# First message-passing layer: product and sum in one stage over gathered up-products, and the bond rows beside the order's tables

## The chip, the cores and the metric

The kernel runs on one core of a Trainium2 chip. The metric is the device time of one execution, in microseconds (us), from the first to the last instruction and what the launch adds around them. A core has five engines that run side by side and meet at semaphores: TensorE (PE in the profile; its weight loads are PEld), VectorE (DVE), ScalarE (ACT), GpSimd (POOL) and SyncE (SP, which here only issues DMAs). An engine's own queue of instructions is named with a q (PEq, DVEq).

## The reference

The network has four graph layers over 50000 nodes with 128 features and 50000 edges. Only the first layer is touched, and one projection of the last. What the first computes, for edges with sender, receiver, a 3-vector and a length:

```python
rhat = edge_vec / (norm(edge_vec) + 1e-12);  Y1 = sqrt(3) * rhat
h = silu(emb(edge_length) @ mlp_w0 + mlp_b0)          # 8 radial basis values -> 64
h = silu(h @ mlp_w1 + mlp_b1)                         # 64 -> 64
w = (h @ mlp_w2 + mlp_b2).reshape(-1, 4, 32)          # four gates of 32
xs = node_feats[:, :32] @ W_up0 / sqrt(32)            # "up": s of the node
xv = einsum('nmc,mk->nkc', node_feats[:, 32:].reshape(-1, 32, 3), W_up1) / sqrt(32)
ss, vv = xs[senders], xv[senders]
m0 = w[:, 0] * ss;           m1 = w[:, 1] * ss * Y1    # scalar, vector
m2 = w[:, 2] * vv;           m3 = w[:, 3] * (vv . Y1) / sqrt(3)
msg_s = segment_sum(concat(m0, m3), receivers);  msg_v = segment_sum(concat(m1, m2), receivers)
out = concat(msg_s @ W_out0, msg_v @ W_out1) / 8 / 16
x = layernorm(x + out)
```

The last layer needs `ea = edge_attr @ W_bond + b_bond` for every edge, in the order of the receivers (the "bond rows").

## The kernel before

Everything is laid out in G = 98 groups of 512 rows (W = 512 is J = 4 tiles of P = 128 rows; T = 392 tiles in all). The program is a row of stages, each a block in which every engine has its own code, with a barrier at its end. A stage's code is written as small parts, and `paced` (L89) sets their order on each engine: at step s of the loop the engine does each part in the order in which they are listed, for group s + lead. So a listed `(gate_part, 3)` works three groups ahead of `(sum_part, 0)`. Parts wait for each other by semaphores only.

The stages that the change touches stand between `count_and_rank`, which sorts the edges, and the first `norm_rows`:

- `order_tables` (L506) loads the sorted edge fields, computes the tables that say where the segments of a group lie (`rank`, `at`, `base`, `hop`, `first`, `off`; VectorE and TensorE in turns, L599 to L643), and then a table of places: for both orders (r and s) 98 groups, of which each is one comparison on VectorE (`picks`, L652) and four matmuls of one column (L571).
- `tensor_product_weights` (L1090) loads the first layer's weights and makes the basis and the unit vectors of all edges.
- `edge_products` (L1191): for each group it gathers 512 rows of x by sender on GpSimd (four indirect DMAs of 128 rows, L1236), transposes them on TensorE (L1381), multiplies by the up weights (L1361), transposes the basis values (L1375), runs the three matmuls of the small network (L1354, L1330, L1337), forms the messages on VectorE (`mix`, L1294 to L1313), transposes them (L1369), multiplies by the out weights (L1346), and stores 512 messages to memory.
- `load_weights` (L1388) loads the weights of the other layers.
- `segment_sum` (L661) with `messages` reads the messages back, sums them by receiver with a matmul against a 0/1 matrix (`equal`, L821; L901), adds the four tiles' sums into a ring of columns (`collect`, four additions of 128 columns, L855) and stores the strip of sums. Beside it `bond_rows` (L1456) gathers edge features (L1477), transposes them (L1515), multiplies by the bond weights (L1524) and stores them. Rows to be gathered lie in rings of SPAN = 7 groups.

## Time and profile before

| | |
|---|---|
| median of 3 runs | 10733.23 us (10729.47 to 10751.06) |
| the profiled execution, its own time | 10733.74 us |
| its span, first to last instruction | 10732.1 us |
| TensorE busy, share of the span | 79% |
| VectorE | 65% |
| ScalarE | 48% |
| GpSimd | 47% |
| mean granted TensorE clock | 0.895 |

Busy time is that of one execution, taken by the profiler. The shares are means over stages that have different limits, so the stages are read one by one below. In rows of the timeline the first number is the start in us, the second the length of the run of equal instructions, and what stands in brackets is how long the engine had sat idle and what ended that. A 128-column f32 matmul is issued as two matmul instructions (the transposes as one).

### The profile page before, as it was taken

How to read it: one execution, taken by the hardware profiler on the slowest of the kernel's cores; microseconds unless marked ns; L12 is line 12 of the kernel's file. 1: busy time of each engine (PE TensorE's matmuls, PEld its weight loads, DVE VectorE, ACT ScalarE, POOL GpSimd, SP SyncE). 2: the span in 40 equal slices, each digit the busy share in tenths (PEclk: the TensorE clock that was granted, in tenths of full speed). 3: DMA queues.
4: the chain of work that ended last, by engine and by line, in shares of the span. 5: the costliest groups of instructions: out<-in, count | busy, mean ns of one | idle time of the engine just before them, and what ended most of it. 6: DMA issues, size and time to landing. Idle time of an engine off the chain costs nothing. (4 is left out here: it accounts for less than half of the span.)

```text
span 10732.1 us, 221104 instructions
## 1 busy us (share of the span) xinstructions
PE 8490.8 (79%) x46692; PEld 6063.2 (56%) x46692; DVE 6939.4 (65%) x22074; ACT 5107.8 (48%) x13139; POOL 5020.4 (47%) x5910
## 2 busy tenths in 40 slices
PE   6899967996655876876788889559985599757997
PEld 1345436774444666765567778556545464455645
DVE  7999975444577556557788658457535583356738
ACT  0366623552135456455466559225542275324648
POOL 0277733555766743733766756770007600373003
PEclk9999977998878999989999889679997799878996
DMA  0000001224666777778887349456554575555648
GB/s 6 1 3 3 3 14 39 66 66 123 205 215 205 207 233 261 207 232 275 254 263 238 105 128 318 145 151 215 194 189 143 153 258 189 163 151 188 217 152 290
DMA packets 966036, 1735.16 MB, mean 162 GB/s; under 512 B 178237, under 2 KB 181378, under 8 KB 965418
## 3 DMA queue, kind: packets, MB, share of 16 engines
q1 hardware_dynamic: 827690, 1496.60, 42.1%
q0 software_dynamic: 137984, 234.70, 9.1%
q8 instruction: 109, 1.79, 0.1%
q14 instruction: 253, 2.07, 0.1%
HBM read 982.50 MB, written 748.13 MB: 161 GB/s over the span
## 5 line engine op out<-in xcount | busy, mean ns | idle before, releaser
L855 DVE TENSOR_TENSOR acc<-acc,part 128x128 f32 (+1 forms) x3136 | 954.7, 304 | 1439.7 <-issue 576.3
L751 POOL DMA_INDIRECT rows<-h,idx x1568 | 1554.1, 991 | 503.4 <-issue 467.4
L1829 POOL MEMSET power<- 128x2 f32 (+1 forms) x6 | 0.6, 100 | 2174.8 <-POOLq L2004 1107.9
L1603 PE MATMUL spread<-z,select 128*128 128x128 f32 x4704 | 685.7, 292 | 295.0 <-issue 162.7
L914 PE MATMUL in<-ident,rows 128*128 128x128 f32 x1176 | 265.7, 366 | 734.7 <-DMA rows<-h,idx 734.7
L1603 PEld LDWEIGHTS spread<-z,select 128*128 128x128 f32 x4704 | 606.1, 202 | 369.2 <-issue 212.7
L901 PE MATMUL part<-equal,rows 128*128 128x128 f32 x3136 | 486.0, 303 | 317.7 <-issue 113.4
L2052 ACT ACTIVATE wide_sb<-wide,affine 128x512 f32<-128x512 f32 x588 | 456.3, 778 | 571.2 <-PE wide L2082 511.4
L485 PE MATMUL look<-table,lo_t 128*128 128x392 f32 x1568 | 699.1, 527 | 6.8
L901 PEld LDWEIGHTS part<-equal,rows 128*128 128x128 f32 x3136 | 436.0, 211 | 441.7 <-issue 331.8
L1860 DVE BATCH_NORM_STATS2 stats<-y 128x512 f32 (+2 forms) x294 | 204.9, 697 | 714.1 <-PE y L2090 714.1
L261 POOL DMA_INDIRECT sorted_r<-out_rows,idx x392 | 383.4, 978 | 576.1 <-DVE idx L387 427.9
L1628 POOL TENSOR_TENSOR inverse<-spread,minus_half 128x4 f32<-128x4 f32 x392 | 465.0, 1186 | 374.6 <-DVE spread L1641 374.5
L1591 ACT COPY z<-z 128x512 f32<-128x512 f32 x784 | 455.9, 582 | 376.5 <-PE z L1583 371.6
L914 PEld LDWEIGHTS in<-ident,rows 128*128 128x128 f32 x1176 | 169.4, 181 | 805.7 <-issue 532.6
L1236 POOL DMA_INDIRECT rows<-in_x,idx x392 | 409.1, 1044 | 388.5 <-PE turn L1381 255.6
L1583 PE MATMUL z<-ident,level 128*128 128x128 f32 x3136 | 497.5, 284 | 99.0 <-ACT level L1564 67.2
L751 POOL DMA_INDIRECT rows<-sb,idx x392 | 383.1, 977 | 403.8 <-ACT idx L765 288.9
L2082 PE MATMUL wide<-z_t,w_gin 128*128 128x512 f32 x1176 | 559.5, 599 | 12.3 <-DMA z_t<-groups 12.3
L751 POOL DMA_INDIRECT rows<-sa,idx x392 | 380.7, 971 | 390.2 <-ACT idx L765 276.1
L411 ACT COPY table<-run 128x392 f32<-128x392 f32 x782 | 380.2, 486 | 368.7 <-PE run L488 368.7
L2090 PE MATMUL y<-wide_sb,w_gin 128*128 128x512 f32 x1176 | 553.1, 593 | 0.8 <-ACT wide_sb L2052 0.8
(356 smaller groups left out, 23862.9 us busy)
## 6 DMA issues: line engine op xcount, KB each, us to landing
near<-sum_r SPq DMA_DIRECT2D x686, 256.0 KB, 4.1
sum_r<-acc SPq DMA_DIRECT2D x392, 256.0 KB, 2.8
own<-self_q SPq DMA_DIRECT2D x294, 256.0 KB
sum_r<-sum_sb SPq DMA_DIRECT2D x294, 256.0 KB, 2.7
plus<-groups SPq DMA_DIRECT2D x294, 256.0 KB, 2.7
groups<-u_t SPq DMA_DIRECT2D x294, 256.0 KB
z_t<-groups SPq DMA_DIRECT2D x294, 256.0 KB
groups<-y_t SPq DMA_DIRECT2D x294, 256.0 KB
```

The costliest lines, as they stand in the source:

```text
L485: nc.tensor.matmul(look_ps[c][:, 0:T], lo_t[:, c, r, :], table[:, c, :], start=True, stop=False)
L751: nc.gpsimd.indirect_dma_start(rows[:, ring, j, :], None, table, bass.IndirectOffsetOnAxis(ap=idx[:, ring, j:j + 1], axis=0)).then_inc(cam ...
L855: nc.vector.tensor_tensor(to, to, of, ALU.add).then_inc(gathered, 1)
L901: last = nc.tensor.matmul(part_ps[par][0][:, j * P:(j + 1) * P], source_rows[:, held, j, :], equal[:, par, j, :], start=True, stop=True)
L914: last = nc.tensor.transpose(in_ps[par][:, j * P:(j + 1) * P], rows[:, ring, j, :], k["ident"][:, :])
L1583: t = nc.tensor.transpose(z_ps[slot % banks][:, j * P:(j + 1) * P], level[:, slot % 2, j, :], k["ident"][:, :])
L1591: nc.scalar.copy(z[:, slot % 2, :, :].rearrange("p j d -> p (j d)"), z_ps[slot % banks][:, :]).then_inc(z_down, 1)
L1603: t = nc.tensor.matmul(spread_ps[par][:, j * P:(j + 1) * P], of[:, par, j, :], by[:, par, j, :], start=True, stop=True)
L1628: nc.gpsimd.tensor_tensor(inverse[:, slot, :], spread[:, slot, :], minus_half[:, :], ALU.pow).then_inc(raised, 1)
L2052: nc.scalar.activation(wide_sb[:, par, h, :], wide_ps[par][h][:, :], ACT.Relu, bias=affine[:, h, 1:2], scale=affine[:, h, 0:1]).then_inc(w ...
L2082: nc.tensor.matmul(wide_ps[par][h][:, :], m["gin1"][:, layer, h * P:(h + 1) * P], z_t[:, slot, :], start=True, stop=True).then_inc(wide, 1)
L2090: t = nc.tensor.matmul(y_ps[par][:, :], m["gin2"][:, layer, h, :], wide_sb[:, par, h, :], start=h == 0, stop=h == 1)
```

## The change

- `load_weights` moves ahead of `order_tables`; it also clears, loads (4 DMAs) and scales the up weights, which the tensor-product weights no longer hold.
- `order_tables` takes two companions. `bond_rows` runs there instead of beside the first sum, with one PSUM bank for each of its two products instead of two, and with the copies that VectorE did now on ScalarE. `table_rows` is new: for each group it loads 512 rows of x in order (a plain DMA), transposes them, multiplies them by the up weights and stores them as table h. The tables' own TensorE work (`tables`) is done at step 16 of the loop, and the places of group g (both orders together, 8 matmuls of one column) come at step g + 16 (`LEAD`), ahead of the companions' work of that step. A further table `rel_r` is made.
- `tensor_product_weights` makes weights in blocks, so that one matmul serves two tiles, which takes 25 loads instead of 15, and transposes the whole basis at once: 28 transposes, 7 copies on ScalarE.
- `edge_sum` replaces `edge_products` and the first `segment_sum`. It gathers rows of h, not of x. The small network takes 2 + 1 + 2 matmuls in place of 4 + 1 + 4. `mix` takes 7 instructions on VectorE in place of 14 and reads the gathered rows directly. The 128 x 256 messages of a tile are summed by receiver in two halves (8 matmuls a group) straight into a strip of 512 columns in PSUM at offsets that TensorE reads from `rel_r`; the strip is zeroed by two matmuls first. `collect` adds the strip with one instruction of 2 x 512 columns. The out weights are applied to the summed strip, 8 groups later (2 matmuls of 512 columns). Messages are no longer stored and read back.

```diff
-def order_tables(nc, k, d):
+def order_tables(nc, k, d, *besides):
...
-        picks = sb("picks", [P, 2, J, P], F16)
-        row = sb("row", [1, T])
+        picks = sb("picks", [P, 2, 2, J, P], F16)
+        row, whole = sb("row", [1, T]), sb("whole", [1, T])
         few = sb("few", [1, 16])
-        before_ps, inner_ps, total_ps, place_ps = ([ps(f"{n}{o}", [P, 512]) for o in range(2)] for n in (
-            "before", "inner", "total", "place"))
+        before_ps, inner_ps = ([ps(f"{n}{o}", [P, 512]) for o in range(2)] for n in ("before", "inner"))
+        first_total_ps, total_ps, place_ps = before_ps, inner_ps, inner_ps
...
-            sp.wait_ge(loaded, 32)
+            paced(sp, *parts("sp", sp), ring=BODY)
+            for other in others:
+                for par in range(2):
+                    for stored in other["stored"]:
+                        sp.wait_ge(stored[par], 16 * (G // 2))
...
+            def tables():
...
+                    nc.tensor.matmul(first_total_ps[n][:, 0:T], k["ones"][:, :], begins[n][:, :], start=True, stop=True).then_inc(ranked, 1)
...
+            def place(i, g, slot):
+                if isinstance(g, int) and g == 0:
+                    tables()
+                for n in range(2):
+                    wait(pe, picked[n], g + 1)
+                    for j in range(J):
+                        last = nc.tensor.matmul(place_ps[n][:, ds(g * J + j)], picks[:, n, slot % 2, j, :], lane[:, :],
+                                                start=True, stop=True, skip_group_check=True)
+                    last.then_inc(placed[n], 1)
+            paced(pe, (place, -LEAD), *parts("pe", pe), ring=BODY)
...
+                if n == 0:
+                    step(nc.vector.tensor_tensor(whole[:, :].rearrange("a (g j) -> a g j", j=J), total[0:1, :].rearrange("a (g j) -> a g j", j=J),
+                                                 total[0:1, 0:T:J].unsqueeze(2).to_broadcast([1, G, J]), ALU.subtract))
+                    step(nc.vector.tensor_copy(k["rel_r"][:, :], whole[:, :]))
...
+            def body(i):
+                for par in range(2):
+                    g = 2 * i + par
+                    for n in range(2):
                         wait(v, placed[n], g - 1)
-                        nc.vector.tensor_tensor(picks[:, par, :, :], k["cols16"][:, 0:P].unsqueeze(1).to_broadcast([P, J, P]),
+                        nc.vector.tensor_tensor(picks[:, n, par, :, :], k["cols16"][:, 0:P].unsqueeze(1).to_broadcast([P, J, P]),
                                                 local[n][:, ds(g * J, J)].unsqueeze(2).to_broadcast([P, J, P]),
                                                 ALU.is_equal).then_inc(picked[n], 1)
-                loop(v, body)
+            loop(v, body)
...
+        "mlp0": [BT * NB, BT // 2, P], "mlp1": [P, P], "mlp2": [P, 2 * P], "mb0": [P, 1], "mb1": [P, 1],
+        "out": [P, 2, P], "basis_t": [BT * NB, T // BT, P], "unit": [P, T, 3], "dir": [P, T, 3]}.items()}
...
+            for tile in range(BT):
+                h = tile % 2
+                sp.dma_start(t["mlp0"][tile * NB:(tile + 1) * NB, tile // 2, h * HID:(h + 1) * HID], w["mlp_w0"]).then_inc(loaded, 16)
+            for h in range(2):
+                half = slice(h * HID, (h + 1) * HID)
...
+                if q >= 2:
+                    pe.wait_ge(turned_out, q - 1)
+                for b in range(4):
+                    at = (4 * q + b) * BT
+                    last = nc.tensor.transpose(turn_ps[q % 2][0:BT * NB, b * P:(b + 1) * P], basis[:, at:at + BT, :].rearrange("p t n -> p (t n)"), k["ident"][:, :])
+                last.then_inc(turned, 1)
...
-def edge_products(nc, k, x, t, messages):
+def edge_sum(nc, k, table, t, sums):
...
+        @block.sync
+        def _(sp):
+            def store(i, g, slot):
...
+                wait(sp, taken, g + 1, passed_sp)
+                sp.dma_start(sums[:, ds(base + at * W, W)], sum_sb[:, slot % 2, :]).then_inc(sent[at], 16)
...
-                wait(pool, rows_up, g - 1, passed)
+                wait(pool, mixed_in, g - SPAN + 1, passed)
...
+            paced(act, (gate_part, 2), (take, late - 1), (hid1_part, 4), (hid0_part, 6), (clear, late - 2), (stage, 8), ring=BODY)
...
+                wait(v, came[ring], 16 * J * (2 * i + slot // SPAN + 1))
+                wait(v, summed, g - 1)
...
+                nc.vector.tensor_tensor(m[:, :, 0:9:8, :], w[:, :, 0:2, :], f[:, :, 0:1, :].to_broadcast([P, J, 2, MUL]), ALU.mult).then_inc(parts, 1)
+                nc.vector.tensor_tensor(part[:, :, :, :], f[:, :, 1:4, :], unit, ALU.mult).then_inc(dots, 1)
+                nc.vector.tensor_tensor(m[:, :, 3:9:2, :][:, :, 0:3, :], f[:, :, 1:4, :], w[:, :, 2:3, :].to_broadcast([P, J, 3, MUL]), ALU.mult)
...
+                nc.vector.tensor_tensor(m[:, :, 2:8:2, :], m[:, :, 8:9, :].to_broadcast([P, J, 3, MUL]), along_dir, ALU.mult)
...
+                spot, = loads(nc, mybir.EngineType.DVE, k["at_r"], g * J, 1, (SPAN - 1) * W, "at most W ranks begin in a group")
...
+                to = acc[:, span, :, ds(spot, W)]
+                nc.vector.tensor_tensor(to, to, part_ps[slot % 2][:, :, :], ALU.add).then_inc(gathered, 1)
...
+            nc.vector.memset(acc[:, :, :, :], 0.0).then_inc(carried, 1)
+            v.wait_ge(carried, 1)
+            paced(v, (mix, 1), (build, 1), (collect, 0), ring=BODY)
...
+            def hid0_part(i, g, slot):
+                wait(pe, hid0_down, g)
+                for pair in range(2):
+                    n = 2 * slot + pair
+                    last = nc.tensor.matmul(hid0_ps[:, pair * P:(pair + 1) * P], t["mlp0"][:, n % pairs, :], t["basis_t"][:, ds(BLOCKS * i + n // pairs), :].rearrange("p a e -> p (a e)"),
+                                            start=True, stop=True)
...
                 wait(pe, gate_down, g)
-                nc.tensor.matmul(gate_ps[:, :, :].rearrange("p j d -> p (j d)"), k["one_rows"][:, :], t["mb2"][:, :], start=True, stop=False)
+                nc.tensor.matmul(gate_ps[:, :], k["one_rows"][:, :], t["mb2"][:, :], start=True, stop=False)
+                for pair in range(2):
+                    last = nc.tensor.matmul(gate_ps[:, pair * 2 * P:(pair + 1) * 2 * P], hid1[:, slot % 2, pair * P:(pair + 1) * P],
+                                            t["mlp2"][:, :], start=False, stop=pair == 1)
+                last.then_inc(gate_up, 1)
+            def sum_part(i, g, slot):
+                par = slot % 2
+                spots = [0] + list(loads(nc, mybir.EngineType.PE, k["rel_r"], g * J + 1, J - 1, (J - 1) * P, "at most P ranks begin in a tile"))
+                wait(pe, gathered, g - 1)
+                for h in range(2):
+                    nc.tensor.matmul(part_ps[par][:, h, :], k["one_rows"][:, :], zero_rows[:, :], start=True, stop=True)
+                wait(pe, built, g + 1)
+                wait(pe, mixed_in, g + 1)
                 for j in range(J):
-                    m = nc.tensor.matmul(gate_ps[:, j, :], hid1[:, par, j * P:(j + 1) * P], t["mlp2"][:, :], start=False, stop=j == J - 1)
-                m.then_inc(gate_up, 1)
-            def out_part(i, g, par):
-                wait(pe, mix0_down, g + 1)
-                wait(pe, mix1_down, g + 1)
+                    for h in range(2):
+                        last = nc.tensor.matmul(part_ps[par][:, h, ds(spots[j], P)], mixed[:, par, j, h * P:(h + 1) * P], equal[:, par, j, :],
+                                                start=False, stop=True, skip_group_check=True)
+                last.then_inc(summed, 1)
+            def product(i, g, slot):
+                span, at = divmod(slot, SPAN)
+                wait(pe, gathered, SPAN * (2 * i + span + 1))
+                wait(pe, taken, g)
+                for h in range(2):
+                    last = nc.tensor.matmul(out_ps[:, :], t["out"][:, h, :], acc[:, span, h, at * W:(at + 1) * W], start=h == 0, stop=h == 1)
+                last.then_inc(made, 1)
+            pe.wait_ge(carried, 1)
+            paced(pe, (sum_part, 0), (product, late), (gate_part, 3), (hid1_part, 5), (hid0_part, 7), ring=BODY)
...
+def table_rows(nc, k, x, m, table):
+    def make(ph):
...
+        def turn_in(pe):
+            def turn(i, g, slot):
+                wait(pe, came[slot % SPAN], 16 * (2 * i + slot // SPAN + 1))
+                wait(pe, x_down, g)
+                for j in range(J):
+                    t = nc.tensor.transpose(x_ps[:, j * P:(j + 1) * P], x_in[:, slot % SPAN, j * P:(j + 1) * P], k["ident"][:, :])
+                t.then_inc(turned, 1)
+            return turn
...
+        def product_in(pe):
+            def product(i, g, slot):
+                wait(pe, x_down, g + 1)
                 wait(pe, out_down, g)
...
+                    t = nc.tensor.matmul(out_ps[:, j * P:(j + 1) * P], x_t[:, slot % 2, j * P:(j + 1) * P], m["up"][:, :], start=True, stop=True)
+                t.then_inc(made, 1)
+            return product
...
+        return {"pool": [], "sp": [(front_in, 5), (store_in, -3)], "act": [(x_down_in, 0), (out_down_in, -2)],
+                "pe": [(turn_in, 1), (product_in, -1)], "stored": [stored]}
...
+        loads.append((m["up"][0:MUL, 0:MUL], w["L0_gnn_W_up0"]))
+        loads += [(m["up"][MUL + c:P:3, MUL * (c + 1):MUL * (c + 2)], w["L0_gnn_W_up1"]) for c in range(3)]
...
+        turn_ps, out_ps = ps("bond_turn", [P, 512]), ps("bond_out", [P, 512])
...
-        return {"pool": [(gather_in, 1)], "sp": [(store_in, -2)], "act": [(rows_down_in, 0)],
-                "v": [(stage_in, 4), (out_down_in, -1)], "pe": [(turn_in, 0), (product_in, -1)], "stored": [stored]}
+        return {"pool": [(gather_in, 0)], "sp": [(store_in, -3)], "act": [(rows_down_in, 0), (out_down_in, -2), (stage_in, 8)],
+                "pe": [(turn_in, 1), (product_in, -1)], "stored": [stored]}
...
-        order_tables(nc, k, d)
+        m = load_weights(nc, k, ctx, w)
+        order_tables(nc, k, d, bond_rows(nc, k, w["edge_attr_128"], m, bonds), table_rows(nc, k, x, m, h))
...
             t = tensor_product_weights(nc, k, {n[len("L0_gnn_"):]: a for n, a in w.items() if n.startswith("L0")}, inner)
-            edge_products(nc, k, x, t, messages)
-        m = load_weights(nc, k, ctx, w)
-        segment_sum(nc, k, "r", d["sum_r"], messages=messages, beside=bond_rows(nc, k, w["edge_attr_128"], m, bonds))
+            edge_sum(nc, k, h, t, d["sum_r"])
```

TensorE in the loop of `edge_products` before: one step, one group. The names are hid and gate (small network), out and up (weights), mix (messages transposed), wave (basis values transposed), turn (gathered rows transposed).

```order
L1330 MATMUL hid<-hid_2601,tp_mlp 64x512
L1335 MATMUL gate<-tp_mb,one_rows 128x512
L1337 MATMUL gate<-tp_mlp,hid_2602 128x128 x4
L1346 MATMUL out<-tp_out,mixed_t 128x128 x8
L1354 MATMUL hid<-wave_t,tp_mlp 64x128 x4
L1361 MATMUL up<-tp_up,rows_t 128x128 x4
L1369 MATMUL mix_2616<-ident,mixed 128x128 x4
L1369 MATMUL mix_2617<-ident,mixed 128x128 x4
L137 REGISTER_ALU
L1375 MATMUL wave<-ident,wave 32x128
L137 ISA
L1381 MATMUL turn<-ident,rows 128x128 x4
```

The same engine in the loop of `edge_sum` after: one step, from its register load on (part is the strip in PSUM; rows that repeat the pattern of register instruction and dynamic matmul are left out, there are six such pairs).

```order
L505 TENSOR_LOAD rel_r
L1394 MATMUL part_7169<-zero_rows,one_rows 128x512 x2
...
L1399 MATMUL part_7169<-equal,mixed 128x128 x2
L1399 ISA
L1399 MATMUL part_7169<-equal,mixed 128x128
...
L1408 MATMUL out<-acc,tp_out 128x512 x2
L1383 MATMUL gate<-tp_mb,one_rows 128x512
L1385 MATMUL gate<-tp_mlp,hid_7159 128x256 x2
L1378 MATMUL hid_7171<-hid_7158,tp_mlp 128x256
...
L1371 MATMUL hid_7170<-tp_basis_t,tp_mlp 128x128 x2
```

The transposes and the up products have left the step, the sum has come into it, and so has a register load ahead of it.

VectorE in the loop of the first sum before, `collect` of one group and what stands around it:

```order
L1498 COPY bond_idx<-edge_r 128x4
L1506 TENSOR_SCALAR bond_out<-bond_out_4387,w_bond_col 128x512
L501 TENSOR_LOAD at_r
L855 ISA
L855 TENSOR_TENSOR acc<-acc,part_4340 128x128
L855 ISA
...
L855 TENSOR_TENSOR acc<-acc,part_4340 128x128
```

VectorE in the loop of `edge_sum` after, from the end of `mix` over `build` to `collect`:

```order
L1335 TENSOR_TENSOR dot<-dot,part 128x128
L140 REGISTER_ALU
L1337 TENSOR_TENSOR mixed<-dot,gate 128x4x32
L1342 ISA
L1342 TENSOR_TENSOR equal<-cols,rank_r 128x512
L505 REGISTER_ALU
L505 TENSOR_LOAD at_r
L140 REGISTER_ALU
L1357 ISA
L1357 TENSOR_TENSOR acc<-acc,part_7169 128x2x512
```

One addition of 2 x 512 columns stands where the sum before had four of 128, and messages and 0/1 matrix are made on the same engine ahead of it.

TensorE in `order_tables` before, the end of the tables' matmuls and the first places:

```order
L563 MATMUL before_1968<-occupied_1961,below 128x392
L564 MATMUL total_1972<-occupied_1961,ones 128x392
L563 MATMUL before_1969<-occupied_1962,below 128x392
L564 MATMUL total_1973<-occupied_1962,ones 128x392
L571 MATMUL place_1974<-lane,picks 128x1 x8
```

The same after, with the first steps behind it (inner_2122 and inner_2123 hold the places of the two orders):

```order
L580 MATMUL before_2121<-begins_2102,ones 128x392
L583 MATMUL before_2120<-occupied_2112,below 128x392
L584 MATMUL inner_2122<-occupied_2112,ones 128x392
L583 MATMUL before_2121<-occupied_2113,below 128x392
L584 MATMUL inner_2123<-occupied_2113,ones 128x392
L592 MATMUL inner_2122<-lane,picks 128x1 x4
L592 MATMUL inner_2123<-lane,picks 128x1 x4
L1612 MATMUL bond_turn<-ident,bond_rows 128x128 x4
L1621 MATMUL bond_out<-bond_rows_t,w_bond 128x512
L1447 MATMUL table_x<-ident,table_x 128x128 x4
L1463 MATMUL table_out<-w_up,table_t 128x128 x4
```

The bond and table work of a step now stands behind the places of group s - 16, and at step 16 behind all of the tables' matmuls.

## Rows read from the trace of the kernel before

**Rows 1.** Busy time by stage: the touched stages, in their order.

```profile
core 0: us, PE busy (x) PEld busy (x) DVE busy (x) ACT busy (x) POOL busy (x), PEclk, DMA share, GB/s
1473.80:1675.20 201.40, 124.17 (x812) 86.92 (x812) 161.18 (x272) 0.00 (x0) 0.63 (x3) 0.53 0.04 16
1675.20:1709.00 33.80, 0.00 (x0) 0.00 (x0) 22.31 (x27) 4.63 (x3) 0.14 (x1) 0.50 0.02 3
1709.00:2502.50 793.50, 784.08 (x5488) 619.45 (x5488) 383.35 (x1666) 418.86 (x785) 409.15 (x392) 0.99 0.21 65
2502.50:2542.40 39.90, 1.48 (x4) 0.79 (x4) 5.85 (x9) 0.00 (x0) 0.00 (x0) 0.50 0.18 37
2542.40:3067.40 525.00, 314.39 (x1372) 225.01 (x1372) 300.14 (x798) 57.45 (x98) 380.56 (x393) 0.80 0.63 197
```

**Rows 2.** Timeline of TensorE, part of two steps of `edge_products`.

```profile
1829.95 2.05 PE L1346 MATMUL out<-tp_out,mixed_t 128*128 128x128 f32 x16
1831.93 1.08 PE L1354 MATMUL hid<-wave_t,tp_mlp 32*64 32x128 f32 x8
1832.95 1.16 PE L1361 MATMUL up<-tp_up,rows_t 128*128 128x128 f32 x8
...
1835.45 1.07 PE L1330 MATMUL hid<-hid,tp_mlp 64*64 64x512 f32 x2
1836.46 0.39 PE L1335 MATMUL gate<-tp_mb,one_rows 3*128 3x512 bf16 x1
1836.77 1.16 PE L1337 MATMUL gate<-tp_mlp,hid 64*128 64x128 f32 x8
1837.86 2.05 PE L1346 MATMUL out<-tp_out,mixed_t 128*128 128x128 f32 x16
```

**Rows 3.** Timeline of TensorE in a later stage: f32 matmuls of 512 columns.

```profile
7901.27 1.88 PE L2090 MATMUL y<-wide_sb,w_gin 128*128 128x512 f32 x4
7902.99 1.88 PE L2082 MATMUL wide<-z_t,w_gin 128*128 128x512 f32 x4
```

**Rows 4.** Instructions of two lines, durations in ns (minimum/median/maximum).

```profile
L501 DVEq TENSOR_LOAD <-at_r x686: 338/345/1096, 2550.3 to 9803.1; - x172
...
L571 PEldq FUSED_REGOPS  x752: 46/46/46, 1520.9 to 1672.9; - x188
```

**Rows 5.** Groups on GpSimd: busy us, mean ns; idle before and what ended it.

```profile
L1236 POOL DMA_INDIRECT rows<-in_x,idx x392 | 409.1, 1044 | 388.5 <-PE turn L1381 255.6 <-issue 96.0 <-DVE idx L1284 36.9
...
L1477 POOL DMA_INDIRECT bond_rows<-in_edge_attr,bond_idx x392 | 380.6, 971 | 196.4 <-issue 108.5 <-DVE bond_idx L1498 86.4 <-PE bond_turn L1515 1.5
```

**Rows 6.** Groups on VectorE by form, over the whole span.

```profile
L855 DVE TENSOR_TENSOR acc<-acc,part 128x128 f32 x2744 | 789.5, 288 | 1287.8 <-issue 566.3 <-PE part L901 398.6 <-DVE acc L855 18.3
...
L855 DVE TENSOR_TENSOR acc<-acc,part 128x256 f32 x392 | 165.3, 422 | 151.9 <-PE part L906 86.2 <-ACT acc L795 13.4 <-issue 10.0
...
L880 DVE MEMSET acc<- 128x14848 f32 x1 | 12.4, 12432 | 3.0 <-issue 3.0
```

**Rows 7.** Timeline of `order_tables`: first table matmul, edge column, first places.

```profile
1485.16 1.64 PE L553 MATMUL before<-key_r,shift 128*128 128x392 f32 x2 [42.75 <-DVE key_r L591]
...
1487.06 0.52 DVE L594 CAST edge_r<-fields 128x392 int32<-128x392 f32 x1
...
1519.67 0.27 PE L571 MATMUL place<-lane,picks 128*128 128x1 f16 x4 [12.48 <-DVE picks L652]
```

**Rows 8.** Timeline of TensorE at the start of `edge_products`, clock at half.

```profile
1725.04 2.08 PE L1361 MATMUL up<-tp_up,rows_t 128*128 128x128 f32 x8
1726.91 0.42 PE L1375 MATMUL wave<-ident,wave 128*32 128x128 f32 x1
1727.12 1.06 PE L1381 MATMUL turn<-ident,rows 128*128 128x128 f32 x4
1728.11 1.77 PE L1330 MATMUL hid<-hid,tp_mlp 64*64 64x512 f32 x2
```

**Rows 9.** Timeline of SyncE's queue in `tensor_product_weights`: four small loads.

```profile
1678.83 1.49 SPq L1120 DMA_DIRECT2D tp_mlp<-in_L_gnn_mlp_w  x4
```

400 lines of the change are left out of this document (193 added, 207 removed).

## The prediction

> **What bounds the kernel now.** Only the stretch from 1473.8 to 3067.4 us is touched, so I read that first, by stage: busy time of each engine in the five stages [rows 1]. Their lengths add to 1593.6 us, and everything else (9140 us with what lies around the span) stays. Then I asked of each stage which engine never rests. In `edge_products` TensorE is busy 784.1 of 793.5 us at a granted clock of 0.99, while VectorE, ScalarE and GpSimd are at about half: TensorE sets the time, and the timeline of one step [rows 2] shows its parts back to back, 7.91 us from one L1346 to the next. In the first sum no engine is full by that table; GpSimd has 380.6 of 525 us. But each of its gathers is followed by 0.30 us in which it waits for nothing that the profile shows (108.5 us "issue" in 356 cases), so that four take 4 x (0.971 + 0.30) = 5.08 us a group, 498 us for 98 groups [rows 5]: the bond gathers are the bound there. `order_tables` is a chain between VectorE and TensorE, with GpSimd and the DMAs idle. The weights' stages are waits for small loads.
>
> So two things are bought: GpSimd's 500 us no longer stand after the 201 us of the tables but over them, and TensorE's work for messages shrinks (no transposes, half the network's columns), while the sum's matmuls come in and the sum's own stage goes.
>
> **load_weights, moved.** 39.9 us [rows 1] plus four loads and a memset of 128 columns: four small loads take 1.49 us of issue [rows 9], with the memset and its wait about 2.7. Now 42.6. It stood on the path and stays there.
>
> **order_tables with its companions.** The bond indices need the column cast at L594, 13.8 us after the stage began [rows 7]; ScalarE copies the first, and the first gather starts at 14.4. From there GpSimd is the bound: 98 x 5.08. VectorE makes twice as many comparisons with two SBUF inputs per group as the sum before did, and the gathers beside busier such work are longer (1044 ns against 971 [rows 5]); I add a third of that difference, 5.11 x 98 = 501. TensorE at full clock needs some 3.7 us a step (bond product 0.86 [rows 3], table product 0.99 [rows 2], two times four transposes at half of rows 8's 0.99 us, places about 0.9), ScalarE some 2.6, so both hide. At step 16 TensorE goes through the tables, which lasted 34.5 us from the first matmul to the first place [rows 7] and gain two VectorE steps, 36. Bond gathers go on meanwhile as far as their ring of 7 groups reaches, 35.6 us less the 2 for landing: I take a pause of 4 us. Behind the last gather (2 us to land, 3 us for two product steps) TensorE still has the places of 17 groups; before, one group of both orders took (1675.2 - 1519.7) / 98 = 1.59 us [rows 1, 7], so 27. With the final copies: 14.4 + 501 + 4 + 5 + 27 + 1.6 = 553. Bounds: 535 if pause and contention are nothing and the places go at 1.3; 575 if the pause is 10 and the gathers go at 5.2.
>
> **tensor_product_weights.** Ten more small loads at 0.37 (plain) to 0.6 us of issue stand ahead of the row that VectorE's chain waits for [rows 9]: 5.5, and 0.9 for larger memsets. At the end come 28 transposes, four in 0.99 us at the half clock [rows 8], with the ScalarE copies beside them: 7.3 with the last copy, of which VectorE's last scalings hid 0.9 before. 33.8 + 5.5 + 0.9 + 6.4 = 46.6.
>
> **edge_sum.** I sum TensorE's step at full clock by distances from one start to the next, since modelled ends overlap. Eight sum matmuls of 128 columns, as L1346: 1831.93 - 1829.95 = 1.98 [rows 2]. Out product on the strip: two f32 matmuls of 512 columns, four instructions in 1.72 us, so 1.72 [rows 3]. Two zeroing matmuls as L1335: 2 x 0.31 = 0.62; the gate's bias 0.31 [rows 2]. Gate 2 x 256 columns and one more of 256 for hid1: half of 0.86 [rows 3] to half of L1330's 1.01 [rows 2], I take 0.47, three times 1.41. hid0 two of 128 at 0.255 (L1354): 0.51. Sum 6.55 us a step, where there were 7.91. Next is GpSimd at 4 x (1.044 + 0.30) = 5.38 [rows 5]. VectorE: an addition of 128 columns from PSUM takes 288 ns and of 256 columns 422 [rows 6], so 1.047 ns a column above 154 ns; `mix` (256, three of 384, three of 128 columns) is 2.9 us, `build` 0.69, `collect` with 1024 columns 1.23, its register load 0.35 [rows 4], together 5.2. ScalarE is near 3.4. TensorE therefore stays the bound, and the sum for group s needs messages of one step earlier, which leaves VectorE a step of slack.
>
> The register load of `rel_r` on TensorE and the six dynamic offsets have no row. Below: nothing, since the queue runs ahead of the matmuls. Above: the longest load seen, 1.096 us, bare. Register instructions take 46 ns [rows 4] and go beside matmuls. I take nothing beyond the sum, because the load stands right behind two queued matmuls of 0.5 us and VectorE's median is 0.345; the upper end is a rival.
>
> The stage as a whole: VectorE first clears the strip buffer, 12.43 us for that size [rows 6], with the small ones 13; filling the pipeline takes about 20 at the half clock. The first 8 steps have no product and go at GpSimd's 5.1: 41. Then 83 x 6.55 = 544. Seven steps without hid0, hid1 and at last gate: 36. Eight products alone with a copy each, 2.7: 22, and 3 for the last store. Together 679, against 793.5 + 525.0 for the two stages (of which the bond part is now counted above).
>
> **The sum.** 42.6 + 553 + 46.6 + 679 = 1321, against 1593.6: 272 us less. The profiled execution took 10733.74 us with its span of 10732.1, within 1 us of the median of the runs, so the forecast is 10733.7 - 272.6 = 10461 us. If the edge step is 6.2 (matmuls at the shortest distances) and order_tables 541, it is 10461 - 34 - 12 = 10415; if the step is 6.9 with order_tables at 560, it is 10502.
>
> **Rival 1: the register load is bare.** TensorE could wait at each step for its own load before the zeroing matmuls. For it: VectorE shows idle "issue" time before L855 of 566 us in 2744 additions, at a load every fourth [rows 6], 0.83 us a load. Against: much of that may be ring and semaphore handling there, and TensorE holds more queued work. Price: 0.35 bare to 1.1 us a step, about 0.8 on the mean, 98 times: +78, so 10539, with the long end at 10569. The Trainium skill (DMA: Bandwidth & Descriptors, Latency and other measured facts) gives a floor of about 600 ns for such a load; the row has 345 ns as its median, so the trace disagrees. By that page, all of it bare, one would have an estimated 59 us more.
>
> **Rival 2: VectorE or GpSimd takes over in the edge loop.** If `collect` runs as long as four additions of 256 columns and the waits inside `mix` add up, VectorE is at 5.2 + 0.8 + 1 or so; a hand-over bound of 7.5 us costs 98 x 0.95 = +93, 10554. GpSimd would bind only if a gather with its 0.30 lasted over 1.64 us. The Trainium skill (GPSIMD Engine Reference, Specifications) says that GpSimd shares its SBUF interfaces with VectorE and contends with instructions of two SBUF inputs; the trace agrees, 1044 against 971 ns.
>
> **Rival 3: TensorE at the half clock in order_tables.** Its clock was 0.80 beside the bond gathers [rows 1]. At 1.2 GHz a step there is about 6.9 us (rows 8: four f32 matmuls 1.87 us, four transposes 0.99), above GpSimd's 5.11. If it held throughout, +98 x 1.8 = 176: 10637. Against: 6.9 in 5.1 keeps TensorE full, and where it was full the clock rose [rows 1].
>
> **Rival 4, slower than before: the half clock in the edge loop.** If the waits in the new step (messages, strip, PSUM bank of the product) make the clock fall to 1.2 GHz, the step goes from 6.55 to about 12 (rows 8 against rows 2: 1.87 to 0.99 for the same four matmuls), +98 x 5.5 = 539: 11000. It decides from 9.3 us a step (6.55 + 272/98), that is, with half of the loop at 1.2 GHz. Against: full rate for 793 us with TensorE as full as I expect it here.
>
> **How the numbers follow.** Forecast 0.57, rival 1 0.18, rival 2 0.06, rival 3 0.07, rival 4 0.04, better than 10415 (both cheap ends) 0.08. From 10410 to 10575 lie the forecast, rival 1, rival 2 and a part of the better case: a little over 0.8. A measurement of this kernel tells some 0.2%, 21 us, from no change. Faster by more: all but rival 4 and an unnamed remainder, 0.95; within it 0.01; slower 0.04.
>
> **What would show it.** In the profile after: `order_tables` at 540 to 570 us with its gathers back to back at 1.25 to 1.3 us and one pause at its 24th group; TensorE all but full in `edge_sum` with 6.4 to 6.9 us a step, granted clock near 1.0; `TENSOR_LOAD <-rel_r` followed by no idle over 0.2 us. Wrong it would be if TensorE's idle time before L1394 adds up to over 30 us (rival 1), if its waits name VectorE's mixed or acc (rival 2), or if the clock in either stage is under 0.8 (rivals 3, 4). An `order_tables` stage near 700 us would say that the companions were not hidden at all, and the gain would be 125 us only.

## The result and the profile after

The changed kernel takes 10458.64 us (median, 10444.86 to 10463.25) against 10731.35 us before: a ratio of 0.9745, 95% interval 0.9733 to 0.9758, or 272.7 us less. The forecast was 10461 us and 272.6 us less. Its profiled execution has a span of 10442.8 us.

The same four stages in the trace after (load weights, `order_tables` with its companions, tensor-product weights, `edge_sum`), as busy times by stretch; [rows 1] holds the five stages of before:

```profile
core 0: us, PE busy (x) PEld busy (x) DVE busy (x) ACT busy (x) POOL busy (x), PEclk, DMA share, GB/s
1472.90:1515.20 42.30, 1.48 (x4) 0.79 (x4) 6.15 (x11) 0.00 (x0) 0.00 (x0) 0.50 0.17 35
1515.20:2080.00 564.80, 377.20 (x2576) 288.26 (x2576) 160.66 (x276) 230.81 (x490) 397.42 (x396) 0.80 0.58 188
2080.00:2123.10 43.10, 6.22 (x28) 4.94 (x28) 22.17 (x27) 8.73 (x10) 0.00 (x0) 0.52 0.02 4
2123.10:2791.60 668.50, 640.76 (x3234) 425.93 (x3234) 435.83 (x898) 282.12 (x589) 397.34 (x393) 0.98 0.25 77
```

Stage by stage, with the forecast beside it:

| stage | before | forecast | after |
|---|---|---|---|
| load weights | 39.9 | 42.6 | 42.3 |
| order_tables and companions | 201.4 | 553 | 564.8 |
| tensor-product weights | 33.8 | 46.6 | 43.1 |
| edge loop (before: edge_products, first sum) | 793.5 + 525.0 | 679 | 668.5 |
| sum | 1593.6 | 1321 | 1318.7 |

That is 274.9 us less in the touched stretch. The two profiled executions differ by 289.3 us; the other 14 us lie in stages whose code did not change, which last 7664.7 us before and 7651.2 us after. In the profiles of the kernels below that same rest lasts between 7643 and 7673 us, so the 14 us are within the scatter.

TensorE in two steps of the edge loop; it answers to [rows 2]:

```profile
2402.53 0.39 PE L1383 MATMUL gate<-tp_mb,one_rows 3*128 3x512 bf16 x1
2402.85 1.13 PE L1385 MATMUL gate<-tp_mlp,hid 128*128 128x256 f32 x4
2403.81 0.59 PE L1378 MATMUL hid<-hid,tp_mlp 128*128 128x256 f32 x2
2404.25 0.61 PE L1371 MATMUL hid<-tp_basis_t,tp_mlp 112*128 x4
2404.79 0.60 PE L1394 MATMUL part<-zero_rows,one_rows 3*128 3x512 bf16 x2
2405.32 2.05 PE L1399 MATMUL part<-equal,mixed 128*128 128x128 f32 x16
2407.21 1.88 PE L1408 MATMUL out<-acc,tp_out 128*128 128x512 f32 x4
2409.02 0.39 PE L1383 MATMUL gate<-tp_mb,one_rows 3*128 3x512 bf16 x1
```

No row has a bracket, so TensorE doesn't rest here (from 2153 to 2741 us it is busy all the time), and one step is 2409.02 - 2402.53 = 6.49 us. From start to start its parts are 0.32 (bias) + 0.96 (gate) + 0.44 (hid1) + 0.54 (hid0) + 0.53 (zeroing) + 1.89 (sum) + 1.81 (out product). Groups on GpSimd and VectorE over the stretch 1430 to 2900 us (busy us, mean ns; idle before, and what ended it):

```profile
L1278 POOL DMA_INDIRECT rows<-h,idx x392 | 397.3, 1014 | 247.2 <-ACT idx L1286 146.6 <-issue 100.6
L1574 POOL DMA_INDIRECT bond_rows<-in_edge_attr,bond_idx x392 | 396.7, 1012 | 135.7 <-issue 117.3 <-ACT bond_idx L1595 14.2 <-PE bond_turn L1612 4.2
...
L674 DVE TENSOR_TENSOR picks<-cols,local 128x512 f16<-128x512 f16 x196 | 125.8, 689 | 298.3 <-PE inner L592 298.2
L1357 DVE TENSOR_TENSOR acc<-acc,part 128x1024 f32 x98 | 119.7, 1221 | 182.4 <-PE part L1399 182.2
```

The bond gathers wait for almost nothing but the fixed 0.30 us between two (117.3 us in all); the wait for TensorE, which is the pause at the tables, is 4.2 us, forecast 4. In the edge loop it is the others that wait for TensorE: VectorE 182.2 us for the sum, and GpSimd for indices that ScalarE hands out as the ring comes free. The addition of 2 x 512 columns takes 1.22 us, forecast 1.23 by the line through [rows 6].

### The profile page after: what moved, and what is told of

Its sections match the earlier page's. It is cut to its first block and busy times, and to the rows that moved or that the text cites. A ratio compares the mean times of both kernels' runs of the same rounds, so it can differ in the third digit from the quotient of the medians.

```text
span 10442.8 us, 212635 instructions
## 1 busy us (share of the span) xinstructions
PE 8279.5 (79%) x44858; PEld 5848.1 (56%) x44859; DVE 6692.9 (64%) x20512; ACT 5143.5 (49%) x13342; POOL 5023.2 (48%) x5910
## 5 line engine op out<-in xcount | busy, mean ns | idle before, releaser
L773 POOL DMA_INDIRECT rows<-h,idx x1568 | 1551.1, 989 | 503.7 <-issue 466.6
L877 DVE TENSOR_TENSOR acc<-acc,part 128x128 f32 (+1 forms) x2744 | 842.4, 307 | 1373.1 <-issue 590.4
L923 PE MATMUL part<-equal,rows 128*128 128x128 f32 x2352 | 359.1, 300 | 291.6 <-issue 110.4
L773 POOL DMA_INDIRECT rows<-sb,idx x392 | 381.9, 974 | 388.0 <-ACT idx L787 272.7
L1278 POOL DMA_INDIRECT rows<-h,idx x392 | 397.3, 1014 | 247.2 <-ACT idx L1286 146.6
L317 DVE TENSOR_SCALAR one_hi<-cols,hi 128x392 f16<-128x392 f16 x1568 | 514.6, 328 | 0.0
```

The lines of the kernel that those rows point to most:

```text
L317: nc.vector.tensor_scalar(one_hi[:, c, slot, :], k["cols16"][:, :], hi[c][:, ds(t)], None, ALU.is_equal).then_inc(done, 1)
L773: nc.gpsimd.indirect_dma_start(rows[:, ring, j, :], None, table, bass.IndirectOffsetOnAxis(ap=idx[:, ring, j:j + 1], axis=0)).then_inc(cam ...
L877: nc.vector.tensor_tensor(to, to, of, ALU.add).then_inc(gathered, 1)
```

## The experiments

Lengths of stages are read as the distance between their first instructions: `order_tables` from GpSimd's first instruction in it to the clearing of the out weights, `edge_sum` from the clearing of its zeros to GpSimd's first instruction of the next stage. Where nothing in them was edited, `order_tables` lasted 560 to 565 us and `edge_sum` 668 to 673 us; differences below 5 us in one profile say nothing. The medians are of four runs, of two for `loads3b`, `loads6`, `picks_twice` and `plain_bond`, and of a single run for `halves` and `quarters`; the argument rests on the lengths of the stages.

| kernel | order_tables | edge_sum | whole, median |
|---|---|---|---|
| changed kernel | 564.8 | 668.5 | 10458.6 |
| zero_act | 559.8 | 603.5 | 10385.1 |
| apart | 670.7 | 668.5 | 10559.1 |
| lead4 | 552.0 | 671.1 | 10450.6 |
| loads3 | 564.4 | 673.0 | 10455.1 |
| loads3b | 561.0 | 669.6 | 10458.3 |
| loads6 | 561.3 | 752.4 | 10534.2 |
| picks_twice | 585.8 | 671.0 | 10470.7 |
| picks_one_input | 545.0 | 673.1 | 10431.1 |
| halves | 555.3 | 671.2 | 10450.2 |
| quarters | 550.6 | 669.2 | 10438.8 |
| plain_bond | 352.3 | 671.0 | 10245.6 |
| all | 528.8 | 589.5 | 10328.6 |

### What the overlap alone is worth

```diff
-        order_tables(nc, k, d, bond_rows(nc, k, w["edge_attr_128"], m, bonds), table_rows(nc, k, x, m, h))
+        order_tables(nc, k, d)
+        rows_apart(nc, bond_rows(nc, k, w["edge_attr_128"], m, bonds), table_rows(nc, k, x, m, h))
```

Here `rows_apart` is a stage that runs the companions' parts and nothing else, and LEAD is 0.

> Undoes the overlap alone: order_tables runs without companions and with the places right behind the tables; the bond rows and the table of up products run in a stage of their own behind it. Theory (GpSimd's gathers bound the companions, the tables hide over them except for tail and pause): order_tables alone about 201 us as before, the companions' stage 98 x 5.08 + 8 = 506 us, together 707 in place of 564.8: the whole +142 us over the changed kernel (10600, ratio to before 0.988). Rival (the companions are stretched by sharing the stage with the tables, so the overlap is worth less): the companions' stage takes under 480 us and the loss is under 115 us.

Measured: 10559.11 us, ratio to before 0.9844 (0.9828 to 0.9861). The two stages, tables first:

```profile
1516.80:1681.70 164.90, 104.06 (x812) 75.44 (x812) 151.22 (x274) 0.00 (x0) 0.61 (x3) 0.52 0.05 20
1681.70:2186.45 504.75, 345.16 (x1764) 255.98 (x1764) 0.00 (x0) 230.95 (x490) 370.58 (x392) 0.84 0.65 204
```

The companions alone take 504.8 us, as expected (506), and 98 x 4 gathers of 0.945 us with 0.305 us between them are 490 of these: the gathers are their bound. The loss is 106 us in the stage and not 142, because the expectation was wrong on the tables: alone they take 165 us, not 201. The change itself makes them shorter. Before, the two orders were worked one behind the other, with 155 us from the first comparison to the last place at 1.59 us a group, and VectorE waited 25.8 us for TensorE (94 times). Now the orders take turns and have four tiles for comparisons in place of two, VectorE waits for nothing, and a group of both takes 1.21 us. Which of the two edits does it was not separated.

```profile
L663 DVE TENSOR_TENSOR picks<-cols,local x196: 683/692/711, 1562.6 to 1680.0; 128x512 f16<-128x512 f16 x196
```

(196 comparisons from 1562.6 to 1680.0; that is 0.60 us each.) So the 275 us come in this way. The joined orders give 201.4 - 164.9 = 36.5. The overlap gives 670.7 - 564.8 = 106. The merged edge loop gives 793.5 + 525.0 - 504.8 - 668.5 = 145: TensorE's step 98 x (7.91 - 6.49) = 139, the sum's old stage 20 more than the companions alone, less 14 for the longer start and end of the new loop. The weights cost 9.3 + 2.4 = 12. This is one way of counting; a kernel with the overlap and the old way of working the places was not run.

### What bounds order_tables

Bond rows come in their stored order by one plain DMA a group on SyncE, in place of four gathers. What this kernel leaves out is the order of the edges, so the last layer sums other rows:

```diff
-                for j in range(J):
-                    nc.gpsimd.indirect_dma_start(rows[:, ring, j, :], None, edge_attr,
-                                                 bass.IndirectOffsetOnAxis(ap=idx[:, ring, j:j + 1], axis=0)).then_inc(came[ring], 16)
+                sp.dma_start(rows[:, ring, :, :].rearrange("p j d -> p (j d)"), block_of(x_rows(edge_attr), n)).then_inc(came[ring], 16)
```

> The bond rows are loaded in their stored order by one plain DMA a group from SyncE in place of four gathers on GpSimd, so the order of the edges is left out and the last layer's sums are wrong; all else stays. Theory (GpSimd's gathers are the bound of order_tables, TensorE next at 2.87 us a step at full clock, and then the tables' 35 us on TensorE are bare): 14.5 + 98 x 3.0 + 35 + 24 = 367 us, between 350 and 400, granted clock near 1 behind the tables. Rival (the DMA queues or the half clock bound it near the gathers' pace already): over 500 us.

Measured: order_tables 352.3 us, expected 367 (350 to 400). Behind the tables:

```profile
1620.00:1860.00 240.00, 233.25 (x2139) 187.80 (x2137) 114.22 (x179) 179.89 (x318) 0.00 (x0) 0.98 0.93 338
```

TensorE is busy 233 of 240 us at a granted clock of 0.98, and the DMA engines are at 0.93 of their time with 338 GB/s. So the gathers are the bound: without them the stage is 212 us shorter, and then TensorE and the DMA engines are both nearly full (which of the two comes first was not separated). It also speaks against rival 3: where TensorE was busy nearly all the time the granted clock was 0.98. In the changed kernel, where it waits for gathers, the mean was 0.80, and as long as gathers ran this cost next to nothing, since GpSimd waited for TensorE 4.2 us in all.

### The tail and the pause

```diff
-LEAD = 16
+LEAD = 4
```

> LEAD 4 in place of 16: TensorE goes through the tables at step 4, and the places of 5 groups instead of 17 are left behind the last bond gather. Theory (the tail is VectorE and TensorE in turns at 1.20 us a group, and the pause for the tables is covered by the ring of 7 groups wherever it comes): order_tables 564.8 - 12 x 1.20 = 550.4 us, nothing else moves. Rival (at step 4 the tables are not ready or the ring not full, so GpSimd pauses longer): the pause on GpSimd grows from 4.2 to over 15 us and the stage stays within 5 us of 565.

Measured: order_tables 552.0 us, 12.8 less, expected 14.4 less; by the 5 us scatter the same. From the end of the last gather to the next stage it takes 15.7 us in place of 31.7. GpSimd's waits in it:

```profile
POOL bond_rows L1574 <- issue: 118.5, 389, 0.3
...
POOL bond_rows L1574 <- PE bond_turn L1612: 7.5, 2, 7.2
```

The pause is 7.5 us instead of 4.2, far from the rival's 15. Even these 3 us can't be put down to the lead: in `zero_act`, `loads3`, `loads3b` and `loads6`, which leave this stage and its LEAD of 16 as they are, the same wait is 5.5, 8.5, 5.2 and 6.8 us. On the whole kernel the gain is at the edge of what can be measured (10450.59 with 10429.99 to 10456.7).

### What bounds the edge loop

```diff
+            def zero(i, g, slot):
+                wait(act, gathered, g - 1)
+                nc.scalar.copy(part_ps[slot % 2][:, :, :], zeros[:, :].unsqueeze(1).to_broadcast([P, 2, W])).then_inc(zeroed, 1)
...
-                wait(pe, gathered, g - 1)
-                for h in range(2):
-                    nc.tensor.matmul(part_ps[par][:, h, :], k["one_rows"][:, :], zero_rows[:, :], start=True, stop=True)
+                wait(pe, zeroed, g + 1)
```

> ScalarE copies zeros over the strip in PSUM one group ahead, in place of TensorE's two zeroing matmuls; the rest is the changed kernel. Theory (TensorE alone sets the edge loop's step, 6.49 us in the trace after): the step loses the 0.53 us from the first zeroing matmul to the first sum matmul and becomes 5.96 us; ScalarE goes from 2.8 to 3.9 us a step and hides. Stage edge_sum 668.5 - 98 x 0.53 = 616 us, the whole some 52 us below the changed kernel (10407 on its median, ratio to before 0.970). Rival (VectorE's chain collect, mix, build or GpSimd is next at once): the step stays at 6.3 or above, gain under 20 us.

Measured: 10385.1 us, ratio to before 0.9679 (0.9663 to 0.9695); edge_sum 603.5 us, 65 less and not 52. One step of TensorE:

```profile
2399.98 0.61 PE L1374 MATMUL hid<-tp_basis_t,tp_mlp 112*128 x4
2400.43 1.95 PE L1400 MATMUL part<-equal,mixed 128*128 128x128 f32 x16
2402.21 1.88 PE L1409 MATMUL out<-acc,tp_out 128*128 128x512 f32 x4
2404.03 0.38 PE L1386 MATMUL gate<-tp_mb,one_rows 3*128 3x512 bf16 x1
...
2405.74 0.61 PE L1374 MATMUL hid<-tp_basis_t,tp_mlp 112*128 x4
```

The step is 2405.74 - 2399.98 = 5.76 us, 0.73 less than 6.49. The distance to the next start, 0.53 us, was too small a price for the two zeroing matmuls: the sum now takes 1.78 us instead of 1.89 and hid0 0.45 instead of 0.54, so part of their time had been booked on their neighbours. Over the stage it is 65 / 98 = 0.66 us a step. What an instruction costs in a full queue is shown by taking it out. TensorE still has no gap in this step (2.7 us of waits between 2160 and 2660 us), so it is still the bound.

### Is the register load on TensorE bare (rival 1)?

> Two further register loads of rel_r on TensorE ahead of the one in use, each 0.767 us in the trace after; the result doesn't use them. Theory (the queue of TensorE runs over 2.5 us ahead of the matmuls, the last load began 3.3 us before its zeroing matmul, so loads are hidden): the step stays within 0.1 us of 6.49, edge_sum under 680 us. Rival (the one load just fits, further ones are bare): +0.77 to +1.53 us a step, edge_sum 740 to 820 us.

This run tells nothing on loads: the compiler dropped the two unused ones, and the trace has 98 loads as before. It serves as a repeat of the changed kernel. So each offset was given a load of its own:

```diff
-                spots = [0] + list(loads(nc, mybir.EngineType.PE, k["rel_r"], g * J + 1, J - 1, (J - 1) * P, "at most P ranks begin in a tile"))
+                spots = [0] + [loads(nc, mybir.EngineType.PE, k["rel_r"], g * J + 1, J - 1, (J - 1) * P, "at most P ranks begin in a tile")[n]
+                               for n in range(J - 1)]
```

> Three register loads of rel_r on TensorE in every step where the changed kernel has one (each offset comes from a load of its own, so that none is left out by the compiler, which had dropped the unused ones of loads3). If each takes the 0.767 us of the one load, 1.53 us more stand on the queue ahead of the zeroing matmuls. Theory (the queue is read more than 2.3 us ahead of the matmuls, so loads are hidden): the step stays within 0.1 us of 6.49, edge_sum 668 to 680 us. Rival (only one fits under the matmuls that are queued): +0.5 to +1.53 us a step, edge_sum 715 to 820 us.

> The same with six loads in a step, 4.6 us by the 0.767 us of one, which is more than the 3.3 us from the start of the last load to its zeroing matmul in the trace after. Theory (what is hidden is the time by which the queue is ahead): loads beyond some 3 us are bare, +1.3 us a step at most 2, edge_sum 790 to 870 us. Rival (loads and matmuls don't meet in one queue at all): edge_sum stays under 680 us.

For `loads6` each of the two halves has three loads of its own. Loads of `loads3b`, then of `loads6`, with minimum/median/maximum in ns:

```profile
L505 PEldq TENSOR_LOAD <-rel_r x294: 761/764/1105, 2146.7 to 2756.6; - x147
```

```profile
L505 PEldq TENSOR_LOAD <-rel_r x588: 761/762/1172, 2149.7 to 2840.1; - x196
```

With three loads, 2.3 us a step, edge_sum stays at 669.6 us. With six, 4.57 us, it is 752.4 us, and the timeline of TensorE shows the wait:

```profile
2406.07 0.61 PE L1371 MATMUL hid<-tp_basis_t,tp_mlp 112*128 x4
2407.44 0.60 PE L1395 MATMUL part<-zero_rows,one_rows 3*128 3x512 bf16 x2 [0.77 <-issue]
```

84 us over 98 steps is 0.85 us a step, so by this estimate some 4.57 - 0.85 = 3.7 us of loads are hidden by the matmuls that already stand in the queue. The expectation took 3.3 us and +1.3 us: right in kind, too high in size. A load on TensorE is not free in itself. Here three in a step are free and six are not.

### Why the gathers take 1.01 us and not 0.94

Four edits of the comparison that makes `picks`: twice into different tiles; as two of 256 columns; as four of 128 columns; and, below, as four with one input tensor.

```diff
-                        nc.vector.tensor_tensor(picks[:, n, par, :, :], k["cols16"][:, 0:P].unsqueeze(1).to_broadcast([P, J, P]),
-                                                local[n][:, ds(g * J, J)].unsqueeze(2).to_broadcast([P, J, P]),
-                                                ALU.is_equal).then_inc(picked[n], 1)
+                        for j in range(J):
+                            last = nc.vector.tensor_scalar(picks[:, n, par, j, :], k["cols16"][:, 0:P], local[n][:, ds(g * J + j)], None, ALU.is_equal)
+                        last.then_inc(picked[n], 1)
```

> Each comparison for the places in order_tables is made twice on VectorE, the first time into a spare tile. Gathers there lasted 1.012 us on the mean, and 0.945 where VectorE was idle (the stage of its own): 392 x 0.067 = 26 us from 196 comparisons. Theory (a gather that starts while a two-input VectorE instruction runs waits for it): mean gather about 1.08 us, +26 us on the gathers, and the tail of 17 groups, paced by VectorE, from 1.2 to 2.4 us a group, +20: order_tables 565 + 46 = 611 us. Rival (the longer gathers come from the table's DMA traffic): mean gather stays at 1.01, order_tables 585 us.

> Each comparison of 512 columns with two input tensors becomes four of 128 columns with one input tensor and a scalar per partition; results are the same. Theory (the two tensor inputs are what delays the gathers): gathers fall from 1.012 to about 0.95 us, order_tables from 565 to about 540 us. Rival A (any VectorE work delays them): gathers stay at 1.0 us or above and the stage at 560 to 570. Rival B (four instructions cost VectorE more than one, 0.69 us): the tail of 17 groups grows by up to 10 us and eats part of the gain.

> Each comparison of 512 columns in order_tables is made as two of 256 columns, still with two input tensors. In the traces a gather that starts while a comparison runs is longer by about what is left of that one instruction, and is not held by the next. Theory (a gather waits for the end of the VectorE instruction at work as it starts): the excess of the mean gather over 0.945 us, 0.067 us with 512 columns, halves to about 0.034, mean 0.98 us, gathers 13 us shorter together. Rival (the excess goes with the total of two-input work, or with the length of the burst): mean stays at 1.01 us.

> The same in four comparisons of 128 columns with two input tensors: instructions as long as in the one-input version, whose gathers lasted 0.952 us on the mean. Theory A (only the length of the single instruction counts): mean 0.945 + 0.067 / 4 = 0.96 us, near the 0.952 of the one-input version. Theory B (two inputs are what holds a gather, one input doesn't): mean clearly above 0.96, towards 1.01. The stage by A: 565 - 18 + about 10 for a longer tail = 557 us.

Mean bond gather between 1700 and 2030 us, where only comparisons run on VectorE: changed kernel 1.014 us, twice 1.009, halves 0.970, quarters 0.958, one input 0.946, and 0.945 in the stage without comparisons (`apart`). The groups of `quarters`, then of `picks_one_input`:

```profile
L1575 POOL DMA_INDIRECT bond_rows<-in_edge_attr,bond_idx x262 | 251.1, 958 | 79.9 <-issue 79.3 <-PE bond_turn L1613 0.6
L675 DVE TENSOR_TENSOR picks<-cols,local 128x128 f16<-128x128 f16 x528 | 113.6, 287 | 216.5 <-PE inner L592 199.6 <-issue 17.0
```

```profile
L1574 POOL DMA_INDIRECT bond_rows<-in_edge_attr,bond_idx x262 | 247.9, 946 | 79.9 <-issue 79.9
L675 DVE TENSOR_SCALAR picks<-cols,local 128x128 f16<-128x128 f16 x534 | 95.9, 274 | 232.9 <-PE inner L592 224.7 <-issue 8.2
```

The table's traffic is the same in all of them, so it is not the cause. The excess over 0.945 us falls with the length of the single two-input instruction (0.069, 0.025, 0.013 us) and is gone with one input (at 128 columns; a longer instruction of one input was not tried). The expectations had 0.98 for `halves`, 0.96 for `quarters` and 0.95 for one input, whose tail grew by 2 us (its rival B allowed 10). A burst of `picks_twice` shows why twice the work costs no more:

```profile
1759.60 0.69 DVE L678 TENSOR_TENSOR picks<-cols,local 128x512 f16<-128x512 f16 x1
1759.65 1.45 POOL L1578 DMA_INDIRECT bond_rows<-in_edge_attr,bond_idx  x1 [0.30 <-issue]
1760.20 0.69 DVE L675 TENSOR_TENSOR spare<-cols,local 128x512 f16<-128x512 f16 x1
1760.81 0.69 DVE L678 TENSOR_TENSOR picks<-cols,local 128x512 f16<-128x512 f16 x1
1761.41 0.94 POOL L1578 DMA_INDIRECT bond_rows<-in_edge_attr,bond_idx  x1 [0.31 <-issue]
```

The gather that starts at 1759.65 is 0.51 us longer, about what is left of the comparison under way (to 1760.20), though two more follow directly. It waits once, for one instruction, and the next gather, 1.76 us later, comes just as the burst has ended. Counted over all gathers of the changed kernel between the first and the last comparison, it is the same: the 214 that start with no comparison under way last 0.945 us on the mean and none over 0.953, even where a comparison begins during them; the 82 that start during one last 1.216 us, and the more of it is left, the longer (with 0.3 to 0.4 us left 0.22 us longer, with 0.6 to 0.7 left 0.50). A burst of comparisons never held two gathers: 69 of 84 bursts held one in the changed kernel, and 72 of 82 in `picks_twice`, though these bursts are twice as long. My expectation for `picks_twice` took the excess as proportional to the work (mean 1.08 us) and was wrong. Its 585.8 us are 16 us of longer tail and a pause of 7.7 us in place of 4.2, which came near the rival's 585 without the rival's cause. The Trainium skill (GPSIMD Engine Reference, Specifications) says that GpSimd contends with VectorE's instructions of two SBUF inputs; the runs agree and add that the length of the single instruction sets the price.

With one input the whole takes 10431.1 us (ratio to before 0.972, 0.970 to 0.974), 27 us below the changed kernel; 20 of them stand in the stage.

### All together

> The changed kernel with four edits together: zeroing of the strip on ScalarE, LEAD 2, comparisons with one input tensor, and TensorE and ScalarE in edge_sum no longer wait for the 12.4 us clearing of the sums' ring, so gathers and the small network start beside it. Theory: order_tables 564.8 - 15 x 1.2 - 26 = 521 us, edge_sum 603.5 (as with zeroing on ScalarE) - 13 = 590 us, the whole 10442.8 - 44 - 78 = 10321 us, ratio to before 0.962. Rivals: the one-input comparison doesn't help (10347); the pause for the tables at step 2 is bare, since the ring is not ahead yet (up to +25).

Measured: 10328.58 us (10323.66 to 10340.99), ratio to before 0.963 (0.9609 to 0.9651), faster than both kernels. The stages:

```profile
1515.90:2044.70 528.80, 362.04 (x2576) 277.70 (x2576) 175.20 (x864) 230.72 (x490) 373.81 (x396) 0.83 0.64 201
2044.70:2087.50 42.80, 5.84 (x29) 4.52 (x30) 22.13 (x26) 8.73 (x10) 0.00 (x0) 0.54 0.02 4
2087.50:2677.00 589.50, 571.67 (x3038) 410.43 (x3038) 433.63 (x898) 374.77 (x687) 402.00 (x393) 0.99 0.30 88
```

edge_sum is 589.5 us, expected 590. Against `zero_act` it gains 14.0 us from starting the network beside the clearing of the ring. order_tables is 528.8 us, expected 521: the expectation took 26 us for the one-input comparisons, which by themselves gave 20. The pause for the tables, now at step 2, is 9.4 us, hardly above the 8.5 of `loads3`, so the rival's 25 us did not come.

## Why the prediction was right, point by point

- **The bounds were read rightly.** The gathers bound the bond rows ([rows 5] gave 5.08 us a group, 498 for 98; `apart` has 504.8 us for the stage), and TensorE bounds the edge loop (`zero_act`). The step of 6.55 us, summed from starts of [rows 2] and [rows 3], came out at 6.49. Its terms missed by up to 0.1 us each, in both directions: sum 1.98 against 1.89, out product 1.72 against 1.81, zeroing 0.62 against 0.53.
- **Some terms cancelled.** order_tables was 12 us too short: the gathers went at 1.012 us, and the 5.11 us a group stands for 0.978, which makes 392 x 0.034 = 13.5 us. Half of that is a slip: the third of the 73 ns in [rows 5] was added once to a group and not to each of its four gathers, which would have given 5.18 and 508 us; the other half is that a third was too little. The edge loop was 10.5 us too long: 83 steps of 0.06 us less are 5, the first sum came after 29.4 us and not 33, and the eight steps without a product took TensorE's 4.77 us and not GpSimd's 5.1. The new weights were 3.5 us too dear. The total is right to 2 us, the terms to 12; that they cancel so well is luck.
- **The tail was right for the wrong reasons.** Forecast 5 + 27 + 1.6 = 33.6 us, measured 31.7 from the end of the last gather (2048.3) to the next stage. But the places went at 1.20 us a group and not at 1.59, the pace before; and in front of them the last rows took 3.0 us to land, and TensorE then 9.6 us for its last product steps, which began at the half clock, where I had put 5 for both:

```profile
2051.26 1.12 PE L1612 MATMUL bond_turn<-ident,bond_rows 128*128 128x128 f32 x4 [3.74 <-DMA bond_rows<-in_edge_attr,bond_idx]
...
2060.86 0.54 PE L592 MATMUL inner<-lane,picks 128*128 128x1 f16 x16
2062.02 0.25 PE L592 MATMUL inner<-lane,picks 128*128 128x1 f16 x4 [0.61 <-DVE picks L674]
```

- **What the prediction did not see** is that working both orders in turn shortens the tables by 36.5 us. Beside the companions this was mostly hidden, and only the tail shows it; the sum was right because GpSimd covers it. The expectation of `apart` failed on it.
- **Rival 1** (bare load) fell: no wait before L1394 but 2.8 us at the loop's ends, and three loads are as free as one. The load is 0.767 us long here, for three values, where the 0.345 us of [rows 4] are one value on VectorE; that the queue hid it, as argued, fits `loads3b` and `loads6`.
- **Rival 2** fell: VectorE waits 182 us for TensorE in the loop. (Its 0.8 us for four additions of 256 columns is 4 x 0.422 - 1.23 = 0.46 by [rows 6].)
- **Rival 3** fell, though the granted clock of the stage, 0.80, stood right at the sign that was named for it: GpSimd, not TensorE, set the pace. Its price was wrong too. The one whole step that the trace shows at the half clock is

```profile
1654.43 1.09 PE L1612 MATMUL bond_turn<-ident,bond_rows 128*128 128x128 f32 x4
1655.32 1.92 PE L1621 MATMUL bond_out<-bond_rows_t,w_bond 128*128 128x512 f32 x2
1657.03 1.06 PE L1447 MATMUL table_x<-ident,table_x 128*128 128x128 f32 x4
1657.88 1.92 PE L1463 MATMUL table_out<-w_up,table_t 128*128 128x128 f32 x8
1659.59 0.40 PE L592 MATMUL inner<-lane,picks 128*128 128x1 f16 x8
1659.85 0.88 PE L1612 MATMUL bond_turn<-ident,bond_rows 128*128 128x128 f32 x4
```

  1659.85 - 1654.43 = 5.4 us and not 6.9 (and at full clock a step takes 2.87 us in `plain_bond`, not 3.7). That is hardly more than the gathers' 5.26, so by estimate even a half clock throughout would have cost some 15 us and not 176.
- **Rival 4** fell: granted clock 0.98 in edge_sum.

## What to carry to other kernels

When a stage is bound by gathers, what stands before it can move over it nearly whole, and the part that stays bare is what runs behind the last gather: shorten that, here by a smaller lead. In a loop that one engine fills, count each of its instructions, and ask of each whether an engine with slack can do it: zeroing PSUM on ScalarE was worth 65 us, a quarter of the whole change. Beside gathers, it paid to give VectorE short instructions, and most to give it short ones with one input tensor (20 us here).

## What the runs showed of the hardware

- A gather of 128 rows takes 0.945 us on GpSimd, with 0.30 us to the next. One that starts while a two-input VectorE instruction runs is held for much of what is left of it, up to 0.52 us with 512 columns; over all gathers of the stretch that is 0.069 us on the mean with 512 columns, 0.025 with 256, 0.013 with 128, and 0.001 with one input tensor and 128 columns.
- A register load of three values lasts 0.76 us on TensorE. Three of them in a step of 6.49 us cost nothing, six cost 0.85 us a step.
- Two zeroing matmuls that showed as 0.53 us cost 0.73 us in the step shown, and 0.66 us over the stage.
